# Expert sum by feature with stationary down weights, and the pair loop written out

## The edit

- The loop over passes 4 to 11 is written out, so all passes are plain instructions with constant addresses and semaphore values.
- The gates of a token are cut into three bf16 parts (high, mid, low), transposed once into 27 rows, and a bf16 product with a 0/1 matrix (`pick`) spreads one expert's gates over the 128 feature partitions in bank 5.
- VectorE multiplies an expert's hidden activations by these spread gates before the down product, instead of scaling the output after it.
- The down product has w2 as stationary weights and the 512 tokens as moving columns, and all nine experts add up in one PSUM bank by feature. The bias b2 comes in by one bf16 product of 27 rows.
- The finished sum is copied to SBUF at the next pass's start, transposed back in its MLP stage into bank 0, and its statistics and end normalisation read that bank. The cross attention phase of TensorE waits for the normalisation.
- The setup makes three bf16 parts of b2 and nine transfers that lay them out in rows; setup tiles share the memory of later ones.

```diff
--- before.py
+++ after.py
...
@@ -184,9 +177,23 @@
         same = sb("same", [128, NB, NE * NE])
         rank = sb("rank", [128, NB, NE])
         gates = sb("gates", [128, NB, NE + 1])
-        gatesT = sb("gatesT", [NE + 1, NT])
+        gate_parts = sb("gate_parts", [128, NB, GROWS], BF16)
+        gate_res = sb("gate_res", [128, NB, NE + 1])
+        gatesT = sb("gatesT", [GROWS, NT], BF16)
+        pick = sb("pick", [128, NE, 128], BF16)
+        b2_parts = sb("b2_parts", [NE + 1, 3, D], BF16)
+        b2_res = sb("b2_res", [NE + 1, D])
+        b2_rows = sb("b2_rows", [GROWS, D], BF16)
+        h_open = sb("h_open", [128, NT])
+        acc_fm = sb("acc_fm", [128, NB, 128])
         silu_a = sb("silu_a", [128, NT])
         hT = sb("hT", [128, 2, NT])
+        enc_tm = acc_fm[:, 0:2, :]
+        encT = acc_fm[:, 2:4, :].rearrange("p a b -> p (a b)")
+        kxf, kxr = h_open[:, 0:T], h_open[:, T:2 * T]
+        kx_parts = silu_a[:].bitcast(BF16)[:, 0:3 * T].rearrange("p (n t) -> p n t", n=3)
+        key_bias, key_res = hT[0:1, 0, 0:T], hT[0:1, 0, T:2 * T]
+        bias_parts = hT[0:1, 1, :].bitcast(BF16)[:, 0:3 * T].rearrange("p (n t) -> p n t", n=3)
         acc = sb("acc", [128, NB, D])
         o_tm = sb("o_tm", [128, NB, D])
         sty = sb("sty", [128, NB, 6])
...
@@ -274,7 +284,9 @@
         gatesT_ps, gatesT_sb = signal("gatesT_ps", 1), signal("gatesT_sb", 1)
         a_ps, b_ps, silu = signal("a_ps", NE + 1), signal("b_ps", NE + 1), signal("silu", NE + 1)
         h_sb, e_ps = signal("h_sb", NE + 1), signal("e_ps", NE + 1)
-        acc_sb = signal("acc_sb", 1 + NB * NE)
+        hp_sb, g_ps = signal("hp_sb", NE), signal("g_ps", NE)
+        gate_split = signal("gate_split", 4)
+        acc_fm_sb, accT_ps = signal("acc_fm_sb", 1), signal("accT_ps", 1)
         o_ready = signal("o_ready", 1)
         o_dma = signal("o_dma", 16)
 
@@ -318,6 +330,7 @@
                 eng.dma_start(o, i).then_inc(loaded.sem, 16)
             return len(jobs)
 
+        sum_tm = ps[:, 0, :].rearrange("p (t f) -> p t f", t=NB)
         FC_BANKS = [6, 7, 5, 4]
         MAX_BANK = [(6, 7, 5)[n % 3] for n in range(20)] + [(6, 7)[n % 2] for n in range(20, 24)] \
             + [(4, 6, 7)[n % 3] for n in range(24, 2 * H)]
...
@@ -343,20 +356,15 @@
 
 
 
-        def program(eng, body):
-            for i in range(-2, 4):
-                body(i, i % 2)
-            with eng.Fori(4, PAIRS - 4, 2) as i:
-                body(i, 0)
-                body(i + 1, 1)
-            for i in range(PAIRS - 4, PAIRS + 3):
+        def program(body):
+            for i in range(-2, PAIRS + 3):
                 body(i, i % 2)
 
         @block.sync
         def _(sp):
             def pair_of(x, j):
 
-                return x[bass.ds(sp.snap(2 * j), 2)].rearrange("b (q p) f -> p (b q) f", p=128)
+                return x[2 * j:2 * j + 2].rearrange("b (q p) f -> p (b q) f", p=128)
 
             def load_x(j):
 
@@ -424,7 +432,11 @@
                     row = HALF * hh + SLOTS + n
                     sp.dma_start(xk_op[row:row + 1, :, :],
                                  bias_parts[:, n:n + 1, :].to_broadcast([1, HP, T])).then_inc(xk_dma.sem, 16)
-            program(sp, body)
+            for s in range(3):
+                for t in range(3):
+                    row = (3 * s + t) * (NE + 1)
+                    sp.dma_start(b2_rows[row:row + NE + 1, :], b2_parts[:, t, :]).then_inc(xk_dma.sem, 16)
+            program(body)
             sp.wait_ge(*o_dma.done(PAIRS - 1))
 
         @block.gpsimd
@@ -434,7 +446,7 @@
                 pool.memset(m, value).then_inc(filled.sem, 1)
 
             for m in (identf, identb, ident_lo, ident_hi, mask_q_lo, mask_q_hi, mask_k_lo, mask_k_hi,
-                      xmask_q_lo, xmask_q_hi, xmask_k_lo, xmask_k_hi):
+                      xmask_q_lo, xmask_q_hi, xmask_k_lo, xmask_k_hi, pick):
                 fill(m[:], 0.0)
             fill(lower[:], 1.0)
             fill(half_neg[:], -0.5)
@@ -473,6 +485,8 @@
                 select(xmask_k_lo[p, 1, :], ALU.is_ge, MASKED, 2, [[1, 64]], -1)
                 select(xmask_k_hi[p, 0:XW], ALU.is_ge, MASKED, -HALF, [[1, XW]], -1)
                 select(xmask_k_hi[p, XW:], ALU.is_ge, MASKED, 2 - HALF, [[1, 128]], -1)
+            for s in range(3):
+                select(pick[:], ALU.not_equal, 1.0, -3 * s * (NE + 1), [[-1, NE], [0, 128]], 1)
             select(lower[:], ALU.is_gt, 0.0, 0, [[1, NE], [-1, NE]], 0)
 
             def power(n_var, n_out, var, out_):
...
@@ -633,7 +647,7 @@
             def experts(j, first, last):
                 for n in range(first, last):
                     e = n - 1 if n else NE
-                    act.wait_ge(*(h_sb.part(j, n) if n else h_sb.before(j)))
+                    act.wait_ge(*(hp_sb.part(j, n - 1) if n >= 2 else h_sb.part(j, n) if n else h_sb.before(j)))
                     act.wait_ge(*a_ps.part(j, n + 1))
                     act.activation(silu_a[:], ps[:, 0, :], ACT.Silu, bias=b1[:, e, 0:1]).then_inc(silu.sem, 1)
 
@@ -671,7 +685,8 @@
                 if exists(i):
                     copy_out(ps[:, 2, :], ctxT[:], sa.nT_ps.done(i), ca.o_ps.before(i - 1), sa.nT_sb, cols[:, BV:BV + 1])
                 if exists(i - 3):
-                    normalise(n_end, acc, acc, (tiny_end[:, 1, :], tiny_end[:, 3, :]), n_end.out, i - 3)
+                    act.wait_ge(*o_ready.before(i - 3))
+                    normalise(n_end, acc, sum_tm, (tiny_end[:, 1, :], tiny_end[:, 3, :]), n_end.out, i - 3)
 
                 used = sa.pv.before(i + 1) if exists(i) else ca.pv.before(i - 1)
                 if exists(i - 1):
@@ -722,7 +737,7 @@
                     high_part(2, kf, k_parts, cols[:, BK:BK + 1], 1.0, sa.k_ps, sa.kr, sa.k_dma, sa.kf, sa.khi, i + 2)
                     values(i + 2, par)
                 if exists(i - 2):
-                    copy_out(ps[0:NE + 1, 7, :], gatesT[:], gatesT_ps.done(i - 2), e_ps.before(i - 2), gatesT_sb)
+                    copy_out(ps[0:GROWS, 7, :].bitcast(BF16)[:, 0:NT], gatesT[:], gatesT_ps.done(i - 2), e_ps.before(i - 2), gatesT_sb)
                     experts(i - 2, 1, 3)
                 if exists(i - 1):
                     copy_out(ps[:, 6, :], ctxT[:], ca.nT_ps.done(i - 1), sa.o_ps.before(i), ca.nT_sb, cols[:, BXV:BXV + 1])
...
@@ -777,6 +792,11 @@
             make(dve.tensor_tensor(key_res[:], key_bias[:], bias_parts[:, 0, :], ALU.subtract))
             make(dve.tensor_copy(bias_parts[:, 1, :], key_res[:]))
             make(dve.tensor_tensor(bias_parts[:, 2, :], key_res[:], bias_parts[:, 1, :], ALU.subtract))
+
+            make(dve.tensor_copy(b2_parts[:, 0, :], b2[:]))
+            make(dve.tensor_tensor(b2_res[:], b2[:], b2_parts[:, 0, :], ALU.subtract))
+            make(dve.tensor_copy(b2_parts[:, 1, :], b2_res[:]))
+            make(dve.tensor_tensor(b2_parts[:, 2, :], b2_res[:], b2_parts[:, 1, :], ALU.subtract))
 
             dve.wait_ge(enc_sb.sem, 3)
             make(dve.tensor_tensor(kxr[:], kxf[:], kx_parts[:, 0, :], ALU.subtract))
@@ -925,37 +945,60 @@
                 dve.scalar_tensor_tensor(out=gates[:, :, 0:NE], in0=rank[:], scalar=1.5, in1=logit[:],
                                          op0=ALU.is_lt, op1=ALU.mult).then_inc(route.sem, 3)
 
+            def split_gates(j):
+
+                def thrice(x):
+                    return x.rearrange("p t (o e) -> p t o e", o=1).to_broadcast([128, NB, 3, NE + 1])
+
+                def rows(s):
+                    return gate_parts[:, :, 3 * s * (NE + 1):3 * (s + 1) * (NE + 1)].rearrange("p t (o e) -> p t o e", o=3)
+
+                dve.wait_ge(*route.done(j))
+                dve.wait_ge(*gatesT_ps.before(j))
+                dve.tensor_copy(rows(0), thrice(gates[:])).then_inc(gate_split.sem, 1)
+                dve.wait_ge(*gate_split.part(j, 1))
+                dve.tensor_tensor(gate_res[:], gates[:], gate_parts[:, :, 0:NE + 1], ALU.subtract).then_inc(gate_split.sem, 1)
+                dve.wait_ge(*gate_split.part(j, 2))
+                dve.tensor_copy(rows(1), thrice(gate_res[:])).then_inc(gate_split.sem, 1)
+                dve.wait_ge(*gate_split.part(j, 3))
+                dve.tensor_tensor(rows(2), thrice(gate_res[:]), rows(1), ALU.subtract).then_inc(gate_split.sem, 1)
+
             def products(j, n):
 
                 e = n - 1 if n else NE
-                dve.wait_ge(*(e_ps.part(j, n - 1) if n >= 2 else e_ps.before(j)))
+                to, sig = (h_open[:], hp_sb) if n else (hT[:, 0, :], h_sb)
+                if n == 0:
+                    dve.wait_ge(*e_ps.before(j))
+                else:
+                    dve.wait_ge(*h_sb.part(j, n))
                 dve.wait_ge(*silu.part(j, n + 1))
                 dve.wait_ge(*b_ps.part(j, n + 1))
-                dve.scalar_tensor_tensor(out=hT[:, n % 2, :], in0=ps[:, 1, :], scalar=b1[:, e, 1:2],
-                                         in1=silu_a[:], op0=ALU.add, op1=ALU.mult).then_inc(h_sb.sem, 1)
-
-            def gather(j, n):
```

(112 more changed lines are left out.)

## What the kernel has to compute

```python
x = hidden_states                          # (32, 256, 128), H = 128, 16 heads of 8
x = x + layernorm(attn_ref(layernorm(x)))  # self attention, cross attention, GELU MLP
x = x + layernorm(ffn_ref(x))

def ffn_ref(x):                            # shared expert + 8 routed experts, top 2
    shared_out = (silu(x @ sw1_a + sb1_a) * (x @ sw1_b + sb1_b)) @ sw2 + sb2
    probs = softmax(x @ gate_w + gate_b)
    topk_probs, topk_idx = top_k(probs, 2)
    cw = sum(one_hot(topk_idx, 8) * topk_probs[..., None], axis=2)
    hr = einsum('bsd,edf->ebsf', x, rw1) + rb1[:, None, None, :]
    out_e = einsum('ebsf,efd->ebsd', swiglu(hr), rw2) + rb2[:, None, None, :]
    return shared_out + einsum('ebsd,bse->bsd', out_e, cw)
```

## Baseline

| what | value |
| --- | --- |
| time, median of 3 runs (lowest to highest) | 1765.04 us (1759.42 to 1765.84) |
| the profiled execution: its own time, span | 1766.79 us, 1765.1 us |
| busy over the span: PE, PEld, DVE, ACT, POOL | 1472.6, 988.6, 1163.1, 982.8, 308.1 us |
| mean granted TensorE clock | 0.937 of full speed |
| chain that ended last, by engine | PE 54%, ACT 15%, DVE 12%, issue 9% |
| one pair outside the loop (L941 at 1209.3 and at 1307.2) | 97.9 us |
| expert stage of one pass, 911.00 to 935.30: PE, DVE, ACT busy | 22.94, 19.04, 9.55 us of 24.30 |
| granted clock 835.00 to 838.00, 838.00 to 846.00, 846.00 to 856.00 | 0.50, 0.88, 1.00 |
| issue of one small setup transfer by the DMA queue (L425) | 0.68 us |

### One profiled run, no edit

The page is one execution under the profiler, slowest core; times in us unless marked ns, Lnnn a source line. Parts: engine busy times, 40 slices in busy tenths (PEclk is TensorE's granted clock), DMA queues, the critical chain, the costliest instruction groups (busy, mean ns, idle before and its releaser), DMA issues.

```text
span 1765.1 us, 43050 instructions
## 1 busy us (share of the span) xinstructions
PE 1472.6 (83%) x16232; PEld 988.6 (56%) x16232; DVE 1163.1 (66%) x3554; ACT 982.8 (56%) x1585; POOL 308.1 (17%) x422
## 2 busy tenths in 40 slices
PE   0377888989998888988998888988898898989867
PEld 0245555655656555665656555665656566656544
DVE  5236766777767676776767666776767776737244
ACT  0143666474756657473756647474756656472632
POOL 3101121121212112121211112121211111011110
PEclk9675989999999989999999989999999999997888
DMA  3222130303021220304022220303022221010000
GB/s 82 48 44 38 27 69 18 52 9 67 9 44 27 41 36 20 56 9 68 9 37 34 41 36 16 61 9 59 18 35 35 38 33 24 11 21 13 14 6 6
DMA packets 79069, 58.30 MB, mean 33 GB/s; under 512 B 10842, under 2 KB 78740, under 8 KB 78868
## 3 DMA queue, kind: packets, MB, share of 16 engines
q1 hardware_dynamic: 75922, 54.40, 17.9%
q10 hardware_dynamic: 2946, 1.12, 0.3%
HBM read 11.57 MB, written 4.19 MB: 9 GB/s over the span
## 4 chain that ended last, share of the span: by engine, by line
PE 54%; ACT 15%; DVE 12%; issue 9%; SPq 5%; POOL 3%; DMA 1%; ACTq 0%; DVEq 0%; POOLq 0%
PE ps L1165 15%; PE ps L1190 7%; PE ps L1117 7%; DVE chunkmax L835 5%; ACT probs L621 4%; PE ps L1064 4%; PE ps L1255 3%; SPq L383 3%; PE ps L1091 3%; PE ps L1082 2%; ACT geluT L644 2%; PE ps L1154 2%; PE ps L1094 2%; ACT x_tm L599 2%; SPq L318 2%
## 5 line engine op out<-in xcount | busy, mean ns | idle before, releaser
L835 DVE TENSOR_REDUCE chunkmax<-ps 128x3 f32<-128x384 f32 (+1 forms) x1024 | 508.0, 555 | 116.2 <-PE ps L1102 110.2
L621 ACT ACTIVATE probs<-ps 128x768 f32<-128x768 f32 (+1 forms) x512 | 404.5, 809 | 190.1 <-PE ps L1097 185.3
L1165 PE MATMUL ps<-zT,w 128*128 128x512 f32 x576 | 287.1, 618 | 2.1 <-ACT silu_a L638 2.1
L638 ACT ACTIVATE silu_a<-ps,b 128x512 f32<-128x512 f32 x144 | 98.5, 684 | 220.8 <-PE ps L1165 219.7
L1190 PEld LDWEIGHTS ps<-w,hT 128*128 128x128 f32 x1152 | 154.3, 193 | 89.1 <-issue 54.4
L1082 PE MATMUL ps<-k_op,q_op 48*128 48x256 bf16 x512 | 149.4, 294 | 64.4 <-DVE chunkmax L835 45.6
L934 DVE SCALAR_TENSOR_TENSOR hT<-ps,b,silu_a 128x512 f32<-128x512 f32 x144 | 108.1, 751 | 112.4 <-PE ps L1165 77.4
L1190 PE MATMUL ps<-w,hT 128*128 128x128 f32 x1152 | 168.8, 283 | 13.4 <-DVE hT L934 13.3
L1064 PE MATMUL ps<-q_op,k_op 51*128 51x256 bf16 x512 | 141.6, 285 | 37.1 <-issue 13.7
L1082 PE MATMUL ps<-xk_op,xq_op 51*128 51x256 bf16 x512 | 148.6, 291 | 10.3 <-DVE chunkmax L835 5.8
L945 DVE SCALAR_TENSOR_TENSOR acc<-ps,gates,acc 128x128 f32<-128x128 f32 x512 | 144.1, 345 | 15.3 <-PE ps L1190 10.0
(11 more groups left out here) (217 smaller groups left out, 3462.5 us busy)
## 6 DMA issues: line engine op xcount, KB each, us to landing
q_op<-q_parts SPq DMA_DIRECT2D x192, 64.0 KB
k_op<-k_parts SPq DMA_DIRECT2D x192, 64.0 KB
xq_op<-xq_parts SPq DMA_DIRECT2D x192, 64.0 KB
x_tm<-in_L_attn_hidden_states SPq DMA_DIRECT2D x16, 256.0 KB, 5.6
x_keep<-in_L_attn_hidden_states SPq DMA_DIRECT2D x16, 256.0 KB, 5.6
out<-o_tm SPq DMA_DIRECT2D x16, 256.0 KB, 2.3
w<-in_L_ffn_rw SPq DMA_DIRECT2D x1, 1024.0 KB
q_op<-maxT SPq DMA_DIRECT2D x32, 24.0 KB
```

Source lines behind the costliest of these rows:

```text
L621: act.activation(probs[:, four % 2, 2 * pair:2 * pair + 2, 0:T + a.seen], ps[:, 2 * (g % 2):2 * (g % 2) + 2, 0:T + a.seen], ACT.Exp).then_ ...
L835: dve.tensor_reduce(chunkmax[:, b, at, :], ps[:, MAX_BANK[n], 0:3 * a.seen].rearrange("p (c n) -> p c n", c=3), AX.X, ALU.max).then_inc(a. ...
L1165: pe.matmul(ps[:, bank, :], w, src[:], start=True, stop=True).then_inc(sig.sem, 1)
```

## A guess before measuring

The prediction took TensorE to set the pace in the steady state. From 1765 us, seams -14, steady passes -8, setup +6 and last pair's end +1.5 summed to 1750; it predicted 1749 us, range 1733 to 1770.

## On the chip

Faster: a run takes 1.6% less time than it did.

The changed kernel takes 1737.98 us (1736.69 to 1739.30, four runs) against 1765.33 us before (1759.42 to 1765.84): a ratio of 0.9842 with a 95% interval of 0.9816 to 0.9867, 27 us less. The profiled execution has a time of 1737.61 us and a span of 1735.8 us. The prediction was 1749 us, in a range of 1733 to 1770 us.

What follows compares the result with a forecast made beforehand.

Steps and rivals of the forecast that it cites:

- TensorE sets the pace in the expert stage: Expert stage: TensorE shows almost no wait, one expert taking 2.6 us, while VectorE has room.
- The loop's seams cost 14 us: Jump back in the loop over passes: a seam is near 5 us, so writing out three saves 14 us.
- The first down product with its bias falls from 3.32 to 1.09 us: TensorE, once a pair: 3.32 us becomes about 0.87 + 0.22, so 2.2 us less.
- Net -0.5 us a pair, -8 us in all: Steady pass: savings and additions together give about -0.5 us a pair, times 16, so -8 us.
- 2.2 and 0.4 off, 1.7 and 0.6 on: Per pair: first down product 2.2 and VectorE ahead of first maxima 0.4 us off; gate spreads 1.7, MLP-stage transposes 0.6 on.
- 1.3 net was forecast: Per pair: eight gate spreads add 1.7 us on TensorE, against some 0.4 us of VectorE's saving on the path.
- the price of the four transposes in the MLP stage, 0.6 us: MLP stage: four more transposes add 0.6 us a pair on TensorE.
- The setup costs 6 us: Start: nine more small transfers ahead of the first transposes, with four small VectorE steps, add 6 us.
- The last pair's end costs 1.5 us: End of the last pair: a transpose, a copy and a wait add 1.5 us.
- The strongest way to the other side: End normalisation delays the attention phase 2.5 us a pair instead of 0.6, giving about 1780 us; slower overall had chance 0.14.

## Looking back

### Why the prediction was right, and which of its terms were not

The outcome is 27 us less, and its main cause is the bias term, next to it the loop. Three runs on the same chip split it: writing the loop out alone gave 1766.3 - 1754.2 = 12 us; adding the bias product in bf16, with its setup, gave 1754.2 - 1723.7 = 30.5 us more, of which the traces show some 18 as undisturbed work and the rest as clock and scatter; and the rest of the change, the sum by feature with its gate spreads and transposes, took 1738.0 - 1723.7 = 14.3 us back. The part that the change is named after costs time.

The forecast of 16 us less was right in its direction and in two of its large terms, the bias product and the setup. It was 11 us too small, because the net of the steady pass was put at half its size and the clock was no term; the range was wide enough for both.

- **TensorE sets the pace in the expert stage, and VectorE's work there is nearly free.** The runs fit this. With the sum by token and more VectorE work than before (1174.6 us busy) the kernel took 1723.7 us; with the sum by feature and 52 us less of it (1122.1) it took 1738.0. No run changed VectorE's work alone.
- **The loop's seams cost 14 us.** The size came out near the 12 us measured, but 5 us is not what a seam costs. Passes that cross one lasted 103 to 104 us against 97.0 to 97.4 for their neighbours, so a seam costs about 6 us and three of them 18 or 19: TensorE was idle for 3.6, 4.0 and 6.1 us and then mostly at half clock for 7 to 10 us (0.50 in the stretch from 835 to 838). The prediction compared 100.3 us in the loop with 97.9 outside. That difference is net: it has in it what a written out pass loses, which the prediction did not see. In the loop ScalarE loaded the table of the exponentials right after its last Silu; written out, the load of 1.28 us stood behind the wait for the first scores, and TensorE then waited for the first exponentials. One added Exp of a 128x1 column after the last Silu, which moves this load, took 19.9 us off the changed kernel (1738.0 to 1718.1) and 15.6 us off the kernel with only the loop written out (1754.2 to 1738.6).
- **The first down product with its bias falls from 3.32 to 1.09 us.** Right: the trace shows 1.08. In the old form four f32 products of 9 rows alternate with the four blocks of the down product, and both take 0.41 us each; a block of the down product by itself takes 0.22 us. In bf16 with 81 rows of parts the bias is one pass of 0.22 us for all four blocks.
- **Net -0.5 us a pair, -8 us in all.** The sign was right, the size was not, and the terms that the prediction lists (2.2 and 0.4 off, 1.7 and 0.6 on) make only -0.3. The undisturbed passes went from 98.0 us (loop written out) to 96.9, so 1.1 us each. By stage, both kernels written out: from the transposes of z, the input of the experts, to the end of the first down product 17.48 us became 15.26, so 2.2 us less. The other experts took 1.1 us more (21.75 to 22.87) where 1.3 net was forecast. The step that was wrong is the price of the four transposes in the MLP stage, 0.6 us: the stage lasts 11.59 us in every written out pass, with them and without, because they fill part of TensorE's wait for the first GELU (0.84 us without them, 0.40 with).
- **The clock was no term of the sum.** A spell is a stretch of 3.4 us at a granted clock of 0.50. In the middle of the span, spells began just as the first down product ended, some 11 us after VectorE's last router step, in three passes before, in four with the loop written out alone and in two with the table load moved besides; with the loop written out alone each made its pass 1.7 us longer (99.5 to 99.8 us against 98.0). One of them, after a stretch in which TensorE had no idle time:

```profile
994.50:998.20 3.70, 3.70 (x18) 2.60 (x18) 0.88 (x2) 0.65 (x2) 0.00 (x0) 1.00 0.60 83
998.20:1001.60 3.40, 3.40 (x6) 1.38 (x6) 1.58 (x3) 0.69 (x1) 0.00 (x0) 0.51 0.58 77
```

  (The columns are the stretch and its length, the busy time of PE, PEld, DVE, ACT and POOL with the number of instructions, the granted clock, and the share and GB/s of the DMA.) None of the five traces with the bias in bf16 has a spell at that place. Why the old form brings them on, and why only in some passes, is open. They also go with scatter: the ten runs with the loop written out alone went from 1746.7 us at a mean granted clock of 0.950 to 1762.4 us at 0.939, while the changed kernel's four stayed within 2.6 us at 0.950 to 0.952.
- **So part of the bias term's 30.5 us is clock.** The two traces differ by 25.1 us (spans 1746.8 and 1721.7): the undisturbed length of the twelve passes in the middle gives 27 us, the four spells 7, the end 1, and the first router step comes 9.9 us later, most of it setup. The undisturbed part is thus 18 us net. The other 5 us up to 30.5 fit the scatter of the kernel with the loop written out alone, whose profiled execution, 1748.5 us, was the second fastest of ten.
- **The sum by feature costs 14 us.** The prediction had this inside its net. Beside the kernel with the sum by token and the same bias product, the experts after the first down product take 22.87 us instead of 21.70, and in undisturbed passes all other stages stay within 0.1 us: the seven gate spreads there hold TensorE 0.22 us each. In both kernels the late table load stands in every pass. Moving it won 1.2 us a pass in the changed kernel but 0.8 in the one with only the loop written out, so that with the load moved the sum by feature may cost less; no run has the bf16 bias and the moved load with the sum by token.
- **The setup costs 6 us.** Right: with TensorE waiting for the b2 rows only at their first use the kernel took 1730.9 us, 7.1 us less.
- **The last pair's end costs 1.5 us.** From the last router step to the end of the span it was 35.2 us with the loop written out alone and 36.3 in the changed kernel, so 1.1 us; no run has this term alone.
- **The strongest way to the other side, the end normalisation holding up the attention phase, did not come about.** It is done 0.9 us before TensorE gets there (856.4 against 857.3).

The loss at the seam has a row of its own, 4.00 us with "issue" ahead of the first matmul after the jump back. The Trainium skill, "Runtime: NRT & Kernel Launch", section "Instruction fetch mechanics", says that a taken branch out of the window of instructions at hand makes the engine wait for a DMA fetch of the target. By that rule the straight passes should show no such stall; the traces agree: with the loop written out alone the longest idle time of TensorE in the middle of the span is 1.57 us, and that is a wait for VectorE.

The table load measures 1283 ns in every trace here. The Trainium skill, "ScalarE: Activation LUTs", section "What ACT_TABLE_LOAD costs", gives about 1283 ns for it, and a drain of about 1380 ns besides. The first part agrees; of the second these traces show nothing at this place: the exponentials start 0.02 us after the load ends (921.25 + 1.28 against 922.55), and where the load follows the Silu at once it starts 0.02 us after it (917.97 + 0.69 against 918.68).

### What to carry to other kernels

Price each part of a change by itself on the engine that sets the pace: here taking a small f32 product with 9 rows out from between the blocks of another product, four times a pass, was worth twice what the restructuring around it cost, and the restructuring took work off an engine that had time and put it on the one that had none. When passes in a loop are shorter than the same passes written out, look for what stands differently ahead of a wait; a table load behind a wait can be moved into idle time by a tiny activation of the same function. Before pricing work added to the busiest engine, look whether it falls into a wait of that engine. A transfer made for a late use should not be waited for at the start.

### What the runs showed that had not been expected

- The place of the automatic table load depends on the form of the program. With the loop put back into the changed kernel, the same ScalarE sequence had the load ahead of the wait for the first scores inside the loop (918.68, no idle time before it, in the passes without a seam) and behind it where written out (921.25, after 3.88 us idle). A pass was 1.3 to 1.6 us shorter in the first form (95.2 to 95.6 us against 96.8).
- Two more table loads stand behind a wait in every written out pass of the changed kernel: GELU's, and that of the cross attention's exponentials:

```profile
848.87 1.28 ACT L658 ACT_TABLE_LOAD   x1 [0.31 <-PE ps L1202]
858.23 1.28 ACT L635 ACT_TABLE_LOAD   x1 [1.83 <-PE ps L1134]
```

  GELU's was loaded without idle time in the loop, and the MLP stage was 0.35 us shorter there (11.24 against 11.59 us). No run moved these two, so what it would bring is not known.
- Small f32 products put between the blocks of a large one slow both. Before, TensorE in the first down product and, 2 us later, in the second, which has no bias:

```profile
907.34 0.49 PE L1190 MATMUL ps<-w,hT 128*128 128x128 f32 x2
907.76 0.48 PE L1192 MATMUL ps<-b,gatesT 9*128 9x128 f32 x2
908.17 0.49 PE L1190 MATMUL ps<-w,hT 128*128 128x128 f32 x2
...
912.49 1.05 PE L1190 MATMUL ps<-w,hT 128*128 128x128 f32 x8
913.38 0.60 PE L1040 MATMUL ps<-identf,ctx_tm 128*128 128x128 f32 x4
```

  A block of the down product with its neighbour of 9 rows takes 908.17 - 907.34 = 0.83 us, half of it each, while the four blocks alone take 913.38 - 912.49 = 0.89 us, 0.22 each. So the bias cost 3.32 - 0.89 = 2.4 us a pair and not only its own 1.7. With the sum by token and the bias in bf16, still block by block, the same took 1.38 us. What in the alternation slows TensorE was not taken apart.
- After a stall at a seam (3.6, 4.0 and 6.1 us before) TensorE runs at half clock for 7 to 10 us, and a pass with a seam lasts 102.9 to 104.0 us against 97.2: the seam costs about 6 us, more than the stall each time. How the excess divides between the half clock and the other engines was not measured.
